# Moving the sizing of the FFN weights, their rounding and one routing step in a fused vision-transformer kernel on eight cores

## The chip, the cores and the metric

The kernel runs on one Trainium2 chip (trn2), on all eight of its cores. Each core computes four of the 32 images with the whole of the weights, and the cores exchange nothing. The metric is the device time of one execution in microseconds (us), which is that of the slowest core. A core has five engines with their own in-order instruction streams: PE (TensorE, matrix products), DVE (VectorE), ACT (ScalarE), POOL (GpSimd) and SP (SyncE, here only DMA issues). They meet at semaphores. The cores of a chip form two dies of four.

## The reference, cut to what matters

Patches of 16x16 pixels become 36 tokens an image with 192 values each; then come a first attention (relative positions), an expert layer, a second attention (rotary, causal, with sinks) and a quantised FFN, each added to the tokens after a layer norm. The parts that the change touches are these:

```python
# expert layer: 8 slots, 64 experts each, 4 of them chosen per token and slot
z = einsum('nd,sdr->nsr', xf, P)
scores = einsum('nsr,smr->nsm', z, C)
topv, topi = top_k(scores, 4)
w = softmax(topv)
h = gelu(einsum('nsr,nskrh->nskh', z, W1[topi]) + b1[topi])
yl = einsum('nskh,nskhr->nskr', h, W2[topi]) + b2[topi]
comb = einsum('nskr,nsk->nsr', yl, w)
out = gelu(comb @ G1 + g1b) @ G2 + g2b

# FFN: both weights are quantised to -1, 0, 1 in units of their mean size
scale = 1.0 / maximum(mean(abs(w)), 1e-5)
w_q = clip(round(w * scale), -1, 1) / scale
```

## The kernel before, in words

A core holds 144 tokens (4 images of 36), in two groups of 72 for everything that has tokens on partitions. Each engine's program is written out by hand in the order in which it runs, with a wait on a semaphore ahead of each step that needs another engine. There is no planner: what stands later in an engine's stream waits for all that stands before it.

**Loads.** SP and ACT issue them. SP's order is: two pieces of the input, `first`, `places0`, `keys0`, `w1`, `sums0`, `choice`, then nine transfers inside the core (`part_stacked`) which stack three bf16 parts of W1 by row into `w_stack` (the page names it `w_parts_by_row`) as soon as POOL has cut them, then `experts`, `w2` (the page's second `pack_w_f`), `ffn` and `attention1`. `ffn` holds both FFN weights in fp32 and their gains.

**First attention's tail.** PE spreads the softmax shares over the heads, ACT copies them (`share0`, one copy a group), DVE multiplies them into the sums, PE projects out and DVE forms `h1` and its layer norm (`norm1`): DVE takes the variance, ACT its root (`scalar_roots`, with its table loaded ahead by `preload(ACT.Sqrt, 7)`), DVE normalises, PE turns (L153), ACT copies. PE fills its waits with products of zeros, `stay_warm(n, bank)`, L590, 512 columns each.

**Routing.** PE forms z and the scores of both halves (4 slots each; `h` counts the halves). For each half DVE finds the 8 largest scores (`find_best`), subtracts the largest from the best four (`centre_best`, L1189, and a copy of them, L1191), ACT takes their exp, DVE sums and inverts them (`shares`, L1201 and L1203), DVE marks the chosen scores (`mark`, L1196) and forms the weights of all 64 experts, zero where not chosen (`weigh`, L1210, two operations). Beside it POOL subtracts the largest from all scores (`centre`, L1432), ACT takes their exp and POOL multiplies by the inverted sum (`share_out`, L1438). PE turns the weights (`turn_weights`, L777 and L784) and DVE and ACT copy them to `wt` (`weights_by_expert`, L581).

**The expert loop.** Every expert of every slot is computed: 128 units of 128 hidden rows by 144 tokens, in 22 sextets of six (the last has two). For sextet i PE does the first product into two of six PSUM banks (`first(i)`, L817), ACT the gelu in place (L1027), DVE multiplies by the weights and writes `hidden` (L1247), and PE does the second product four units at a time (`second(k)`, L836). PE's stream in lap i is `first(i + 3)`, which waits for DVE's product of sextet i, and then the `second` calls that sextet i completes. Sextets 0 to 10 belong to half 0, the rest, from within sextet 10 on, to half 1, whose weights are marked at lap 1 and weighed at lap 3 on DVE, turned on PE at laps 4 (`TURN_AT`, three heads) and 5 (the last head, which waits for ACT's copy of the three), and copied by ACT at laps 7 and 8.

**Sizes and rounding of the FFN weights.** In the same loop ACT adds up the absolute values of the weights in three pieces, after the gelus 3, 4 and 6 (`W_WITH`; L1044, `accum_out`; it writes to the tensor of the rounded weights, which is overwritten later). At lap 9 (`W_AT`) PE adds the three sums over the partitions with products by ones, one column each (L862; fp32, so six passes). At laps 10 and 11 DVE makes the two steps and their inverses (L1237, L1241). POOL waits for these (`w_scaled`) and scales and clips the weights (L1456, L1459) before it forms `hb2`; ACT rounds them to bf16 in the second attention and before the FFN.

## Time and profile before

| | |
|---|---|
| time, median of 3 runs | 116.98 us (116.72 to 117.52) |
| the profiled execution | 116.52 us |
| its spans, slowest and fastest core | 114.5 us (cores 2 and 5), 112.0 us (core 3) |
| busy on core 5: PE, DVE, ACT, POOL | 99.9, 68.6, 61.5, 32.3 us |
| products of zeros among PE's 99.9 us | 31.3 us, 119 instructions |
| granted clock, mean of each die | 0.985 and 0.982 |

The span runs from a core's first to its last instruction; the execution's own time lies some 2 us above the longest span. PE's busy time counts the products of zeros, so its share says little. All times in rows are counted from the start of that core's span. A core whose input landed later does everything later by as much, so stages are compared between cores by differences. PE's clock is granted at one of two levels, 1.2 and 2.4 GHz; 1.00 in a row is the upper one.

### The profile page before, as it was taken

Reading aid. Unit: us, or ns where it says so; the run is one execution under the profiler, and the core shown is the slowest. Engines: PE = TensorE matmul, PEld = TensorE weight load, DVE = VectorE, ACT = ScalarE, POOL = GpSimd, SP = SyncE. Lnnn points to the kernel's source line nnn. Section 1 sums busy time; section 2 is a strip of 40 time slices with the busy share of each in tenths; the row PEclk is TensorE's granted clock in tenths of the full one; section 3 lists DMA queues with packets and bytes.
Section 4 is the critical chain, followed back from the end, with each engine's and each line's share of the span. In section 5 each row is a group of like instructions: output and inputs, shape, how many; then the busy total and the mean of one; then the engine's idle time right before and its main releaser. Section 6 shows DMA issues by size and latency. Waiting matters only on the chain.

```text
span 114.5 us, 3073 instructions; the slowest of 8 cores (112.0 to 114.5 us)
## 1 busy us (share of the span) xinstructions
PE 99.9 (87%) x1301; PEld 64.0 (56%) x1301; DVE 68.6 (60%) x180; ACT 61.5 (54%) x111; POOL 32.3 (28%) x45
## 2 busy tenths in 40 slices
PE   1996999999999997949999799977699999979961
PEld 0444658777785454525576556624397688434430
DVE  5200530468426479699866499983722966875971
ACT  2200121347461756978798667926556476298620
POOL 4000029999940025665000089100300000003000
PEclk9999999999999999995589999999999999999997
DMA  3999994995979999960000000000000000000001
GB/s 67 237 259 239 385 354 161 258 236 119 265 178 248 349 318 296 323 229 3 6 0 0 6 0 0 6 0 0 0 0 0 6 6 6 3 0 0 0 0 39
DMA packets 3893, 13.16 MB, mean 115 GB/s; under 512 B 1080, under 2 KB 1736, under 8 KB 3368
## 3 DMA queue, kind: packets, MB, share of 16 engines
q1 hardware_dynamic: 3480, 11.86, 35.5%
q10 hardware_dynamic: 400, 1.11, 4.2%
q8 instruction: 10, 0.16, 0.6%
q14 instruction: 3, 0.02, 0.1%
HBM read 9.61 MB, written 0.11 MB: 85 GB/s over the span
## 4 chain that ended last, share of the span: by engine, by line
PE 58%; DVE 23%; DMA 7%; issue 4%; ACT 4%; SPq 0%; DVEq 0%
PE banks L590 11%; DMA x_and_tok_w<-in_emb_dram 7%; DVE hidden L1247 7%; PE banks L817 6%; PE banks L836 5%; PE banks L680 3%; PE banks L743 3%; PE banks L252 3%; PE banks L891 3%; PE banks L690 3%; PE banks L654 2%; PE banks L698 2%; PE banks L277 2%; PE banks L267 2%; PE banks L240 2%
## 5 line engine op out<-in xcount | busy, mean ns | idle before, releaser
L590 PE MATMUL banks<-zeros 128*128 128x512 bf16 x119 | 31.3, 396 | 2.3 <-DVE zeros L1121 2.3
L1247 DVE TENSOR_TENSOR hidden<-banks,weights_by_expert 128x864 f32<-128x864 f32 (+1 forms) x22 | 21.6, 1024 | 2.9 <-ACT banks L1027 2.7
L1027 ACT ACTIVATE banks<-banks 128x864 f32<-128x864 f32 (+1 forms) x22 | 18.6, 856 | 5.4 <-PE banks L817 5.3
L590 PEld LDWEIGHTS banks<-zeros 128*128 128x128 bf16 x119 | 11.2, 101 | 13.5 <-DVE zeros L1121 2.3
L817 PE MATMUL banks<-z_parts_by_row,w_parts_by_row 99*128 99x144 bf16 x128 | 13.2, 245 | 3.2 <-DVE hidden L1247 2.4
L817 PEld LDWEIGHTS banks<-z_parts_by_row,w_parts_by_row 99*128 99x128 bf16 x128 | 8.9, 105 | 9.2 <-DVE hidden L1247 4.0
L836 PE MATMUL banks<-hidden,pack_w_f 128*16 128x144 f32 x256 | 13.2, 313 | 0.3 <-DVE hidden L1247 0.3
L596 ACT ACT_TABLE_LOAD x8 | 10.3, 1283 | 2.2 <-issue 2.1
L147 ACT ACTIVATE ln_rstd<-ln_mean_var,pack_first_f 72x1 f32<-72x1 f32 x6 | 1.8, 294 | 14.3 <-DVE ln_mean_var L113 14.3
L1463 POOL TENSOR_TENSOR y_gained<-y,pack_ffn_f 72x512 f32<-72x512 f32 x1 | 1.3, 1266 | 23.5 <-DVE y L1360 23.5
L836 PEld LDWEIGHTS banks<-hidden,pack_w_f 128*16 128x16 f32 x256 | 5.5, 100 | 4.1 <-DVE hidden L1247 1.4
L1408 POOL CAST w_part<-pack_w_f 128x544 bf16<-128x544 f32 x4 | 2.4, 636 | 14.7 <-DMA pack_w_f<-in_pack_w_f_dram 14.7
L654 PE MATMUL banks<-x_and_tok_w 128*72 128x192 f32 x24 | 5.3, 363 | 1.2 <-DMA x_and_tok_w<-in_emb_dram 1.2
L1456 POOL TENSOR_SCALAR pack_ffn_f<-pack_ffn_f,w_inverse 96x2048 f32<-96x2048 f32 (+1 forms) x2 | 2.9, 1438 | 12.2 <-DVE w_inverse L1241 12.1
L1127 DVE TENSOR_TENSOR h<-banks,pack_first_f 72x192 f32<-72x192 f32 x2 | 0.7, 338 | 9.0 <-DMA pack_first_f<-in_pack_first_f_dram 9.0
L654 PEld LDWEIGHTS banks<-x_and_tok_w 128*72 128x72 f32 x24 | 3.8, 163 | 3.3 <-DMA x_and_tok_w<-in_emb_dram 2.2
L1423 POOL TENSOR_TENSOR w_part<-pack_w_f,w_part 128x544 bf16<-128x544 f32 x4 | 4.8, 1221 | 0.1
L1415 POOL TENSOR_TENSOR pack_w_f<-pack_w_f,w_part 128x544 f32<-128x544 f32 x4 | 4.7, 1217 | 0.0
L1432 POOL TENSOR_TENSOR expert_exp<-expert_scores,best 128x320 f32<-128x320 f32 x2 | 1.5, 746 | 9.6 <-ACT expert_scores L1008 9.6
L891 PE MATMUL banks<-xnT_and_ones,pack_attention_f 97*128 97x144 f32 x24 | 3.4, 291 | 0.9 <-DVE xnT_and_ones L176 0.9
L304 ACT ACTIVATE a_probs<-a_probs 128x432 f32<-128x432 f32 (+1 forms) x4 | 2.3, 574 | 3.2 <-DVE a_probs L298 3.2
L891 PEld LDWEIGHTS banks<-xnT_and_ones,pack_attention_f 97*128 97x128 f32 x24 | 3.0, 190 | 1.5 <-issue 1.0
(174 smaller groups left out, 172.6 us busy)
## 6 DMA issues: line engine op xcount, KB each, us to landing
w_parts_by_row<-w_part SPq DMA_DIRECT2D x6, 512.0 KB, 5.4
pack_ffn_f<-in_pack_ffn_f_dram SPq DMA_DIRECT2D x1, 1760.0 KB, 13.5
pack_attention_f<-in_pack_attention_f_dram SPq DMA_DIRECT2D x1, 1452.5 KB, 15.6
pack_w_f<-in_pack_w_f_dram SPq DMA_DIRECT2D x1, 1088.0 KB, 13.0
pack_w_f<-in_pack_w_f_dram SPq DMA_DIRECT2D x1, 1024.0 KB, 6.8
pack_sums_f<-in_pack_sums_f_dram SPq DMA_DIRECT2D x1, 800.0 KB, 15.3
pack_qkv_f<-in_pack_qkv_f_dram ACTq DMA_DIRECT2D x1, 576.0 KB, 10.8
pack_keys_f<-in_pack_keys_f_dram SPq DMA_DIRECT2D x1, 512.0 KB, 11.1
```

The source lines that it names most:

```text
L252: last = self.nc.tensor.transpose(out, pair, self.ident[:, :])
L590: nc.tensor.matmul(ps[:, bank, :], zeros[:, 0:128], zeros[:, :], start=True, stop=True)
L596: nc.scalar.activation(act_junk[0:1, column:column + 1], zeros[0:1, 0:1], function)
L654: last = nc.tensor.matmul(ps[0:GT, p, 0:E], emb[:, k, group(p)], emb[:, k, NT:NT + E], start=k == 0, stop=k == PK - 1)
L680: last = nc.tensor.matmul(ps[first_row:first_row + wide, bank, g * NT:(g + 1) * NT], held[w][:, a, g, :], xnT0[:, a, 0:NT], start=a == 0, ...
L817: last = nc.tensor.matmul(to[:, n // 3, n % 3 * NT:(n % 3 + 1) * NT], w_stack[:, s, c * 128:(c + 1) * 128], z_stack[:, s, :], start=True, ...
L836: last = nc.tensor.matmul(to[HP * j:HP * j + R_, :], held["W2"][:, u * R_:(u + 1) * R_], hidden[:, at_unit(u):at_unit(u) + NT], start=Fals ...
L891: last = nc.tensor.matmul(ps[:, bank, g * NT:(g + 1) * NT], held[w][:, a, g, :], xnT2[:, a, 0:NT], start=a == 0, stop=a == 1)
L1027: nc.scalar.activation(units, units, ACT.Gelu_apprx_tanh).then_inc(gelu_done, 1)
L1247: nc.vector.tensor_tensor(own.rearrange("p (b n) -> p b n", b=banks), units, weights_of(i).rearrange("p (b u) t -> p b (u t)", b=banks), A ...
L1415: last = nc.gpsimd.tensor_tensor(W1[:, cols], W1[:, cols], w1_parts[0][:, cols], ALU.subtract)
L1423: last = nc.gpsimd.tensor_tensor(w1_parts[2][:, cols], W1[:, cols], w1_parts[1][:, cols], ALU.subtract)
```

## The change

- `ffn` is issued by SP right behind `choice`, ahead of the stacking transfers; before, it stood behind `w2`.
- ACT sums the sizes in the first attention's tail: the `w_out` piece between the two copies of `share0`, the two `w_in` pieces behind `preload(ACT.Sqrt, 7)` and ahead of the roots of `norm1`. The order of the pieces is changed to match.
- PE's products by ones stand between the warm-up and the turns of `norm1`, with six products of zeros ahead of them instead of seven.
- DVE makes steps and inverses ahead of the copy of z.
- DVE's order in the routing: `find_best(1)` and `centre_best(1)` stand ahead of `shares(0)`.
- PE turns the last head of half 1 at lap 6 instead of 5, ACT copies it at lap 9 instead of 8.
- POOL waits for both `weigh` steps before it scales the FFN weights.

```diff
-W_PIECES, W_WITH, W_AT, TURN_AT = ((0, 0, 1024), (0, 1024, 2048), (1, 0, 768)), (3, 4, 6), 9, 4
+W_PIECES, TURN_AT = ((1, 0, 768), (0, 0, 1024), (0, 1024, 2048)), 4
...
-                for pack in ("places0", "keys0", "w1", "sums0", "choice"):
+                for pack in ("places0", "keys0", "w1", "sums0", "choice", "ffn"):
                     load(sp, pack)
...
                 load(sp, "w2")
-                load(sp, "ffn")
                 load(sp, "attention1")
...
                 await_pack(pe, "choice")
-                stay_warm(7, 7)
+                stay_warm(6, 7)
+                pe.wait_ge(w_measured, len(W_PIECES))
+                for n, (k, _, _) in enumerate(W_PIECES):
+                    last = nc.tensor.matmul(weight_total(k), all_ones[:, :], w_sums[:, n:n + 1], start=n == 0,
+                                            stop=n != 1, skip_group_check=True)
+                last.then_inc(w_totalled, 1)
                 for p in range(GROUPS):
                     norm1.tensor(pe, p)
...
-                    if i == TURN_AT + 1:
+                    if i == TURN_AT + 2:
                         pe.wait_ge(wt_copied[1], 1)
                         turn_weights(1, range(HH - 1, HH))
-                    if i == W_AT:
-                        pe.wait_ge(wt_copied[1], 2)
-                        pe.wait_ge(w_measured, len(W_PIECES))
-                        for n, (k, _, _) in enumerate(W_PIECES):
-                            last = nc.tensor.matmul(weight_total(k), all_ones[:, :], w_sums[:, n:n + 1], start=n == 0,
-                                                    stop=n > 0, skip_group_check=True)
-                        last.then_inc(w_totalled, 1)
...
+                def measure(n):
+                    k, lo, hi = W_PIECES[n]
+                    w, to = (ap[:].rearrange("p a n -> p (a n)")[:, lo:hi] for ap in (held[("w_in", "w_out")[k]], w_q[k]))
+                    nc.scalar.activation(to, w, ACT.Abs, accum_out=w_sums[0:w.shape[0], n:n + 1]).then_inc(w_measured, 1)
...
                     nc.scalar.copy(share0[:, p, :], ps[0:4 * HD, 4 + p, 0:HG * GT]).then_inc(share0_ready, 1)
+                    if p == 0:
+                        await_pack(act, "ffn")
+                        act.wait_ge(sums_cleared, 2)
+                        measure(0)
                 preload(ACT.Sqrt, 7)
+                measure(1)
+                measure(2)
...
-                    if i == TURN_AT + 4:
+                    if i == TURN_AT + 5:
                         act.wait_ge(wt_turned, 3)
                         copy_weights(nc.scalar.copy, 1, range(HH - 1, HH), range(2))
-                    if i == W_WITH[0]:
-                        await_pack(act, "ffn")
-                        act.wait_ge(sums_cleared, 2)
-                    if i in W_WITH:
-                        n = W_WITH.index(i)
...
                 dve.wait_ge(sentinels, 2)
+                dve.wait_ge(w_totalled, 1)
+                for k, size in enumerate((E * 2 * FF, E * FF)):
+                    nc.vector.tensor_scalar(w_step[:, k:k + 1], weight_total(k), 1.0 / size, Q_EPS,
+                                            ALU.mult, ALU.max).then_inc(w_scaled, 1)
+                dve.wait_ge(w_scaled, 2)
+                nc.vector.reciprocal(w_inv[:, :], w_step[:, :]).then_inc(w_scaled, 1)
...
                 find_best(0)
                 centre_best(0)
-                shares(0)
                 find_best(1)
                 centre_best(1)
+                shares(0)
                 mark(0)
...
-                    if i == W_AT + 1:
-                        dve.wait_ge(w_totalled, 1)
...
-                    if i == W_AT + 2:
-                        dve.wait_ge(w_scaled, 2)
-                        nc.vector.reciprocal(w_inv[:, :], w_step[:, :]).then_inc(w_scaled, 1)
...
                 pool.wait_ge(w_scaled, 3)
+                pool.wait_ge(weighed, HALVES)
```

## Rows read from the trace of the kernel before

**Rows 1.** The list of cores: span and mean granted TensorE clock

```profile
core 3: 112.0 us, clock 1.000
...
core 5: 114.5 us, clock 0.963
```

**Rows 2.** The chain of waits of core 2: start us, us, what

```profile
57.23 0.84 ACT w_out_rounded L1044 x2
```

**Rows 3.** The page of core 5, groups: xcount | busy us, mean ns | idle before

```profile
L1247 DVE TENSOR_TENSOR hidden<-banks,weights_by_expert 128x864 f32<-128x864 f32 (+1 forms) x22 | 21.6, 1024 | 2.9 <-ACT banks L1027 2.7
```

**Rows 4.** Core 2's timeline, DVE: start us, busy us, operation, idle before it

```profile
64.78 0.23 DVE L1237 TENSOR_SCALAR w_steps<-banks 128x1 f32<-128x1 f32 x2 [1.44 <-PE banks L862]
```

**Rows 5.** Core 3's timeline, PE's matmuls

```profile
55.64 0.55 PE L817 MATMUL banks<-z_parts_by_row,w_parts_by_row 99*128 99x144 bf16 x6
...
57.15 0.33 PE L777 MATMUL banks<-pack_first_f,weights_twice 128*128 128x128 f32 x1 [0.96 <-ACT weights_by_expert L581]
...
58.16 0.55 PE L817 MATMUL banks<-z_parts_by_row,w_parts_by_row 99*128 99x144 bf16 x6
...
60.10 0.55 PE L817 MATMUL banks<-z_parts_by_row,w_parts_by_row 99*128 99x144 bf16 x6
...
61.34 0.77 PE L862 MATMUL banks<-w_sums,all_ones 128*128 128x1 f32 x6
...
62.04 0.68 PE L836 MATMUL banks<-hidden,pack_w_f 128*16 128x144 f32 x16
...
63.48 0.55 PE L817 MATMUL banks<-z_parts_by_row,w_parts_by_row 99*128 99x144 bf16 x6 [0.75 <-DVE hidden L1247]
```

**Rows 6.** Core 5's timeline, PE's matmuls

```profile
58.90 0.55 PE L817 MATMUL banks<-z_parts_by_row,w_parts_by_row 99*128 99x144 bf16 x6
...
65.97 0.55 PE L817 MATMUL banks<-z_parts_by_row,w_parts_by_row 99*128 99x144 bf16 x6 [0.75 <-DVE hidden L1247]
```

**Rows 7.** The page of core 5, DMA issues: KB each, us to landing

```profile
pack_ffn_f<-in_pack_ffn_f_dram SPq DMA_DIRECT2D x1, 1760.0 KB, 13.5
```

**Rows 8.** Core 2 in windows of 1 us; last columns PE clock, DMA share, GB/s

```profile
19.00:20.00 1.00, 1.00 (x15) 0.85 (x14) 0.57 (x1) 0.00 (x0) 0.95 (x3) 1.00 0.30 111
35.00:36.00 1.00, 1.00 (x8) 0.86 (x7) 0.30 (x1) 0.00 (x0) 0.00 (x0) 1.00 0.42 117
46.00:47.00 1.00, 1.00 (x9) 0.47 (x7) 0.89 (x3) 0.98 (x2) 0.00 (x0) 1.00 1.07 298
```

**Rows 9.** Core 2's timeline, PE's matmuls

```profile
36.50 1.69 PE L590 MATMUL banks<-zeros 128*128 128x512 bf16 x7
...
38.16 0.33 PE L153 MATMUL banks<-pack_first_f,ln_xn 72*96 72x72 f32 x2
...
38.64 0.33 PE L153 MATMUL banks<-pack_first_f,ln_xn 72*96 72x72 f32 x2 [0.15 <-DVE ln_xn L119]
...
44.64 0.54 PE L817 MATMUL banks<-z_parts_by_row,w_parts_by_row 99*128 99x144 bf16 x6
```

**Rows 10.** Core 2's timeline, ACT in the first attention's tail

```profile
32.40 0.33 ACT L998 COPY share<-banks 64x216 f32<-64x216 f32 x1 [1.11 <-PE banks L277]
...
34.04 0.20 ACT L596 ACTIVATE act_junk<-zeros 1x1 f32<-1x1 bf16 x1
...
37.08 0.29 ACT L147 ACTIVATE ln_rstd<-ln_mean_var,pack_first_f 72x1 f32<-72x1 f32 x1 [2.83 <-DVE ln_mean_var L113]
```

**Rows 11.** Core 2's timeline, the routing

```profile
44.30 0.72 POOL L1438 TENSOR_TENSOR expert_exp<-expert_exp,exp_total 128x320 f32<-128x320 f32 x1 [0.58 <-ACT expert_exp L1022]
44.37 0.68 DVE L1189 TENSOR_TENSOR best_exp<-best 128x20 f32<-128x20 f32 x1
...
46.24 0.89 DVE L1210 SCALAR_TENSOR_TENSOR weights_twice<-scores_marked,expert_exp 128x320 f32<-128x320 f32 x2
46.25 1.28 ACT L1027 ACT_TABLE_LOAD   x1
...
48.23 1.06 DVE L581 COPY weights_by_expert<-banks 128x864 f32<-128x864 f32 x1 [0.80 <-PE banks L784]
```

More of the change, by code:

```diff
@@ L1033, in _ @@
                         copy_weights(nc.scalar.copy, 1, range(HH - 1), range(2))
-                    if i == TURN_AT + 4:
+                    if i == TURN_AT + 5:
                         act.wait_ge(wt_turned, 3)
                         copy_weights(nc.scalar.copy, 1, range(HH - 1, HH), range(2))
-                    if i == W_WITH[0]:
-                        await_pack(act, "ffn")
-                        act.wait_ge(sums_cleared, 2)
-                    if i in W_WITH:
-                        n = W_WITH.index(i)
-                        k, lo, hi = W_PIECES[n]
-                        w, to = (ap[:].rearrange("p a n -> p (a n)")[:, lo:hi] for ap in (held[("w_in", "w_out")[k]], w_q[k]))
-                        nc.scalar.activation(to, w, ACT.Abs, accum_out=w_sums[0:w.shape[0], n:n + 1]).then_inc(w_measured, 1)
                 act.wait_ge(g1_done, 1)
@@ L1233, in _ @@
                         dve.wait_ge(wt_copied[1], 2)
-                    if i == W_AT + 1:
-                        dve.wait_ge(w_totalled, 1)
-                        for k, size in enumerate((E * 2 * FF, E * FF)):
-                            nc.vector.tensor_scalar(w_step[:, k:k + 1], weight_total(k), 1.0 / size, Q_EPS,
-                                                    ALU.mult, ALU.max).then_inc(w_scaled, 1)
-                    if i == W_AT + 2:
-                        dve.wait_ge(w_scaled, 2)
-                        nc.vector.reciprocal(w_inv[:, :], w_step[:, :]).then_inc(w_scaled, 1)
                     if 6 * i >= HELD:
```

## The prediction

> **What bounds the kernel now.** I read the list of cores first, because the time is that of the slowest one: core 5, whose page is shown, needs 114.5 us [rows 1], and core 2 the same; I follow the stages on core 2 and compare the others with it. The whole profiled execution took 116.52 us, 2.0 us above that span and 0.46 us below the median of 116.98 us; I sum against 116.52 and carry the difference over to the median. Next the chain of waits of core 2: over the 22 sextets of the expert product it runs through DVE's `hidden`, PE and, once, the activation that sums a weight piece [rows 2]. The page's group of `hidden` products says how near that loop is to DVE's pace: 22 products, 21.6 us busy, and only 2.9 us idle just before them, 2.7 of it for ACT [rows 3]. The timeline of DVE adds what that group leaves out, because the idle time stands before another line: 1.44 us before the weight-step operation, released by PE's sum L862 [rows 4]. PE's own timeline on core 3, whose mean clock is 1.000 [rows 1], shows the other half [rows 5]. PE is in step with DVE: two laps without a stall, from 58.16 to 60.10, take 1.94 us, 0.97 each, and 22 DVE products in 21.6 us are 0.98 each. So neither engine can make up what it loses, and every stall of PE in this loop is a loss at its end.
>
> **The loop: what leaves it.** (a) The turn of the last head of half 1 stands one lap later on PE. Before, PE sat idle 0.96 us at 57.15 for ACT's copy of the first heads [rows 5]. That copy came late because ACT had the `w_out` sum, 0.84 us, in front of it [rows 2]. Both causes go: ACT has the copy done 0.8 us sooner and PE asks for it a lap (0.97 us) later. The turn's own work, some 0.4 us, stays. (b) L862 goes from the loop: it starts at 61.34 and the next product at 62.04, 0.70 us of PE. (c) DVE waits for L862 before product 10 and so PE waits for DVE at 63.48, 0.75 us idle [rows 5]. That wait and the small DVE operations behind it go with it. The sum on a core like 3 is 0.96 + 0.70 + 0.75 = 2.4 us. Following each lap through (first product of lap i+3 after `hidden` i, then ACT's gelu, then DVE) leaves PE contiguous from the first product of sextet 8 on, and one more small gap of 0.2 us near 64.5 closes as well: 2.6 us. The other two weight sums cost nothing now, since ACT finished them before PE delivered the next sextet; ACT becomes freer, but is not the bound. What is late next is PE itself, at 0.97 us a lap; more than 2.7 us cannot come out of this loop.
>
> **The same on a core with a lowered clock.** Core 5, mean clock 0.963 [rows 1], spent its low phase in this loop. Its first products of sextet 8 start at 58.90 and those of sextet 13 at 65.97, 7.07 us apart [rows 6], against 55.64 to 63.48, 7.84 us, on core 3 [rows 5]. It has 0.77 us less idle time to lose, because PE was behind anyway: 2.6 - 0.8 = 1.8 us. The slowest core sets the time, and which one has the long low phase is not mine to choose, so I take 2.2 us, the middle between 1.8 and 2.6, and keep both ends.
>
> **The load.** The FFN pack (1760 KB [rows 7]) is issued behind `choice` rather than behind `w2`, so on SP's queue it now stands ahead of nine stacking transfers, `experts` and `w2`. The early loads run out near 20 us: the DMA share in 19 to 20 is 0.30 [rows 8]. At 298 GB/s, the rate at 46 to 47 us when this pack moved before, it takes 6.0 us and lands near 26. ACT wants it at 31.3, after the first copy of the shares: 5 us in hand. Everything behind it is pushed back by at most 6.0 us. The last stacking transfer was through before the dip to a share of 0.42 at 35 to 36 [rows 8], so it lands by about 42, less whatever the idle share before that takes up. PE first uses the stack at 44.64 [rows 9]: 2.6 us in hand at worst. `w2` is wanted after 51 us and lands earlier than that; `attention1` no longer has FFN ahead of it after the stack and comes no later. Cost nothing; the cover is those 2.6 us, and beyond it each us costs one.
>
> **The sums in the tail.** ACT stands idle 1.11 us ahead of its second share copy at 32.40, so the first one ends near 31.3 [rows 10]. The `w_out` sum takes 0.84 us [rows 2] and a short read of its accumulator, so it ends near 32.3, in the gap. The Sqrt table load follows as before and its dummy activation ends at 34.24; two sums of 1024 columns instead of 768, by the ratio 1.1 us each and with their reads 1.2, end near 36.6; the first root is wanted at 37.08 [rows 10]. 0.4 us in hand. Abs needs no table of its own between Gelus in the trace before; under Exp and Sqrt I have no row. Should it reload under Sqrt, the cost would be up to two loads of 1.28 us, 2.6 us less the 0.4 in hand = 2.2 us. ACT's loads each stand at a change of Exp, Sqrt, Gelu or Silu only, never at a Copy or Identity, and Abs under Gelu behaves as those do, so I take zero. The Trainium skill, "ScalarE: Activation LUTs", section "Table sets: the hidden batching unit", says that cheap functions, abs among them, are in every set; by that the cost is zero, and the trace agrees for Gelu's set.
>
> PE: seven warm-up products start at 36.50 and the first turn of norm 1 starts at 38.16, the second at 38.64 [rows 9]. One warm-up less gives 1.69 / 7 = 0.24 us; L862 takes the 0.70 of above. So the first turn starts near 38.6, the second right behind at 38.75, where it stood at 38.64: 0.1 us on the path (between 0.1 and 0.5, the latter if nothing of it is absorbed). DVE's wait for the total stands ahead of the copy of z; the total is there near 38.6, while z is the product of the very turns that PE does next, so the steps, 0.23 us for the first two [rows 4], lie in idle time.
>
> **The routing order.** DVE now finds and centres half 1's best before the shares of half 0. Before, it stood still for ACT's small exp ahead of the shares, and the centring of half 1, only 20 elements a row, began at 44.37, just behind GpSimd's product of 44.30, and ended with it at 45.05, after 0.68 us [rows 11]. A held start explains that; unheld I put it at 0.2 us. After, the best of half 1 fills the wait (0.1 us gained) and the centring meets no GpSimd product (0.5 us gained), so the marking ends 0.6 us sooner, at 45.6. But GpSimd's product of half 0 now waits for the shares: 44.6 to 45.3, and its centring of half 1, as large, runs behind it to 46.05. The weighing takes two SBUF inputs like the operation that was held at 44.37, so I let it wait until 46.05, against 46.24 [rows 11]: 0.2 us gained. The Trainium skill, "SBUF — State Buffer", section "Who interferes with whom", says that a VectorE operation with two SBUF inputs blocks against a GpSimd one that reads SBUF; the row agrees. Without such a wait it would start at 45.6, 0.6 us sooner; but ACT's exp of half 1 waits for that same centring, 0.3 us later than before, and the Gelu table load of 46.25 (1.28 us) goes behind it: gelu 0 at 47.8, then ACT's copy of the last head, until near 49.05, against 49.3 for DVE's copy that starts at 48.23 [rows 11]. Product 0 needs both, so 0.2 us either way; bounds 0 and 0.5. GpSimd's rounding waits for both weighings, behind everything else that it has to do before `hb2`, and runs beside products that read PSUM, as it did. Nothing waits for it before the second attention.
>
> **The sum.** -2.2 - 0.2 + 0.1 = -2.3 us: the profiled execution 114.2, the median 116.98 - 2.3 = **114.7 us**. From the bounds alone: most -2.6 - 0.5 + 0.1 = -3.0, least -1.8 - 0 + 0.5 = -1.3.
>
> **Rivals.** (1) Clock: a core pays for a second low phase. Core 5's mean clock of 0.963 [rows 1] is 0.037 x 114.5 = 4.2 us of full-speed time missing; three sextets in hand, 2.9 us, take most of it, 1.3 us reach the end. If one more such phase falls on the slowest core, 114.7 + 1.3 = 116.0. For it: phases fall at different times on different cores; against: the loop becomes denser. Chance 0.12. (2) The stalls come back: the ring of three sextets meets another wait (the half-1 copy at product 10, the 8 extra products at sextet 14), and only L862's 0.70 us and part of the wait is saved: 1.0 us less 0.1, 116.1. For it: PE and DVE have equal pace and nothing spare; against: each wait, followed lap by lap, is met. Chance 0.10. (3) The other side: the stack lands late. PE's first product waits for all nine stacking transfers. It decides once FFN pushes them by over 8.6 us instead of 6.0; from a push of 11 the whole gain is used up, and at 13 the kernel is slower at 119. For it: the DMA share was 1.07 where the pack moved before [rows 8], so it shares nothing with a neighbour; against: the arithmetic above has 2.6 us spare. Chance 0.05. (4) The table reload of 2.2 us: 116.9. Chance 0.03. Forecast case: 0.70.
>
> **How the numbers follow.** The forecast spans 113.7 to 115.7; rivals 1 and 2 lie at 116.0 and 116.1, so the range goes to 116.3, and it starts at 113.5. 1% is 1.2 us and about what a measurement can tell here; faster by that means below 115.8. Forecast case and a third of rivals 1 and 2, and a gain above the bounds: 0.80; within 1%: 0.13; slower: 0.07.
>
> **What would show it.** Right: no idle time of DVE before its weight steps in the loop, none of PE before the last turn of half 1; sextet laps of 0.97 from sextet 8 on; the root of norm 1 no later against the attention's end; L862 ending near 38.6; centring of half 1 near 0.2 us; a weighing held by GpSimd. Wrong: PE's first expert product waiting for a DMA, more than nine table loads, or a slowest core with a longer low phase than core 5 has now.

## The result and the profile after

The changed kernel needs 121.08 us (median of 4 runs, 120.01 to 122.67) against 117.25 us (4 runs, 116.72 to 117.92) for the kernel before on the same chip: a ratio of 1.029, 95% interval 1.024 to 1.034. It is slower by 3.4 us by the ratio. In some executions the cores of a die run slower whatever the kernel; every ratio here leaves them out while the medians count them, so that quotients of medians can differ from the ratios. The prediction, 114.7 us with a range of 113.5 to 116.3, was wrong in its sign.

The profiled execution took 121.18 us. Its list of cores (span, mean granted TensorE clock) answers to [rows 1]:

```profile
core 2: 116.4 us, clock 0.969
core 3: 119.1 us, clock 0.957
```

Core 3, the fastest before at 112.0 us, is now the slowest. Its page names, in the groups (busy, mean ns, idle time just before them) and the queues:

```profile
q8 instruction: 10, 0.16, 0.6%
...
L1245 DVE TENSOR_TENSOR hidden<-banks,weights_by_expert 128x864 f32<-128x864 f32 (+1 forms) x22 | 21.3, 1024 | 0.9 <-ACT banks L1035 0.7
...
L267 PE MATMUL banks<-a_probs_by_key,va 36*32 36x36 f32 x192 | 2.9, 205 | 3.8 <-issue 3.8
```

The first thing to see is that the loop, the aim of most of the change, did what was forecast: DVE stands idle 0.9 us ahead of these products, where core 5 had 2.9 [rows 3] and core 3 itself 1.8. The second is the last line. The weighted sums of the first attention, which the change doesn't touch, have 3.8 us of idle time in front of them, and its releaser is "issue": PE waited for nothing that the profile shows. The third is the queue named "instruction": 10 packets, 0.16 MB, 16 KB each. It had 10 packets before, too.

**Where the time went.** The timeline of PE on core 3 in the first attention (start, busy, operation, idle before):

```profile
22.62 1.04 PE L240 MATMUL banks<-KT,QT 32*36 32x36 f32 x95 [0.19 <-DVE QT L1140]
26.18 0.19 PE L240 MATMUL banks<-KT,QT 32*36 32x36 f32 x1 [2.52 <-issue]
...
31.64 0.44 PE L267 MATMUL banks<-a_probs_by_key,va 36*32 36x36 f32 x26
35.91 0.58 PE L267 MATMUL banks<-a_probs_by_key,va 36*32 36x36 f32 x22 [3.82 <-issue]
```

The same two groups on the same core before, in one piece each:

```profile
21.52 1.06 PE L240 MATMUL banks<-KT,QT 32*36 32x36 f32 x96 [0.19 <-DVE QT L1140]
...
27.86 0.63 PE L267 MATMUL banks<-a_probs_by_key,va 36*32 36x36 f32 x48
```

PE stops in the middle of a group of equal products that wait for nothing: ahead of the last of 96, and ahead of the last 22 of 48. Those are the same two instructions on every core that stops; the first stop lasts 0.65 to 3.72 us on seven cores, the second 1.37 to 5.46 us on all eight. Before, only the second one existed, 0.95 us on core 0, 1.08 us on core 2 and 0.52 us on core 1. Core 3 in windows (busy time of PE, PEld, DVE, ACT, POOL; PE clock, DMA share, GB/s) shows what goes with it:

```profile
24.00:28.00 4.00, 1.82 (x34) 1.52 (x34) 1.56 (x3) 0.31 (x1) 3.86 (x6) 1.00 1.04 225
...
32.00:36.00 4.00, 0.18 (x15) 0.09 (x10) 0.44 (x2) 0.00 (x0) 1.32 (x2) 0.87 1.04 187
36.00:40.00 4.00, 4.00 (x52) 3.92 (x52) 0.39 (x1) 1.83 (x5) 0.00 (x0) 0.50 1.05 215
```

Every engine but POOL empties while PE stands, the DMA share stays above 1, and PE, idle for nearly four microseconds, then runs the next four at a granted clock of 0.50, its lower level of 1.2 GHz. `hidden` of sextet 0 starts at 56.50 instead of 47.41, 9.1 us later. Of these 1.1 us were there already at L240 (this core's input landed later), and the two stops make 6.3 us; for the 1.7 us that are left the rows show the low clock behind the second stop. So the stops cost more than they last. From that sextet to sextet 15 it then takes 17.34 us instead of 20.13, and the span ends 7.1 us later.

**Who held the instructions.** The queues of core 2 in a window of 0.25 us tell when an instruction packet moved. In 23.00 to 23.25, and in 32.25 to 32.50, each time the first such window of that packet:

```profile
q8 instruction: 1, 0.02, 22.0%
...
q8 instruction: 1, 0.02, 35.8%
```

And core 2's PE resumes at:

```profile
25.46 0.19 PE L240 MATMUL banks<-KT,QT 32*36 32x36 f32 x1 [2.29 <-issue]
...
35.29 0.39 PE L267 MATMUL banks<-a_probs_by_key,va 36*32 36x36 f32 x22 [2.47 <-issue]
```

Before, on core 2, the packet moved from 27.25 on and PE resumed 2.8 us later:

```profile
30.01 0.39 PE L267 MATMUL banks<-a_probs_by_key,va 36*32 36x36 f32 x22 [1.08 <-issue]
```

On core 2 each stop ends 2.5 to 3.0 us after a packet began to move (25.46 - 23.0, 35.29 - 32.25). On core 3 it is 2.7 and 3.4 us (packets from 23.50 and 32.50 on). Between the two stops core 2 has 124 products and as many weight loads in the trace, some 250 instructions; 16 KB over 250 is about 65 bytes each. That is an estimate from those rows. Over the whole kernel the page counts 1300 products and 1300 weight loads, which is a little over ten times 250, and the queue has ten packets. The Trainium skill, "Runtime: NRT & Kernel Launch", section "Instruction fetch mechanics", has the same sizes: blocks of 16 KiB, 256 instructions, which the sequencer fetches over a DMA queue of its own while it runs the block before. It also calls the cost of crossing a block "mostly hidden"; here it is not, once the DMA engines have a long line.

### The profile page after: what moved, and what is told of

The parts are those of the page before. It is cut to its first block, busy times and chain, and to the rows that moved or that the text cites. A ratio compares the mean times of both kernels' runs of the same rounds, so it can differ in the third digit from the quotient of the medians.

```text
span 119.1 us, 3070 instructions; the slowest of 8 cores (115.4 to 119.1 us)
## 1 busy us (share of the span) xinstructions
PE 100.0 (84%) x1300; PEld 64.8 (54%) x1300; DVE 68.5 (58%) x180; ACT 61.2 (51%) x111; POOL 31.5 (26%) x45
## 4 chain that ended last, share of the span: by engine, by line
PE 60%; DVE 16%; issue 9%; DMA 7%; ACT 5%; POOL 1%; SPq 0%; DVEq 0%; POOLq 0%
PE banks L590 15%; DVE hidden L1245 7%; DMA x_and_tok_w<-in_emb_dram 7%; PE banks L840 5%; PE banks L821 4%; PE banks L679 3%; PE banks L742 3%; PE banks L252 3%; PE banks L888 3%; PE banks L689 3%; PE banks L277 3%; PE banks L697 3%; PE banks L653 2%; PE banks L267 2%; PE banks L240 2%
## 5 line engine op out<-in xcount | busy, mean ns | idle before, releaser
L590 PE MATMUL banks<-zeros 128*128 128x512 bf16 x118 | 32.5, 409 | 2.3 <-DVE zeros L1121 2.3
L821 PE MATMUL banks<-z_parts_by_row,w_parts_by_row 99*128 99x144 bf16 x128 | 11.6, 227 | 2.5 <-DVE hidden L1245 2.5
L840 PE MATMUL banks<-hidden,pack_w_f 128*16 128x144 f32 x256 | 12.0, 290 | 0.3 <-DVE hidden L1245 0.3
L821 PEld LDWEIGHTS banks<-z_parts_by_row,w_parts_by_row 99*128 99x128 bf16 x128 | 8.0, 98 | 7.5 <-DVE hidden L1245 3.8
L267 PE MATMUL banks<-a_probs_by_key,va 36*32 36x36 f32 x192 | 2.9, 205 | 3.8 <-issue 3.8
L1395 POOL TENSOR_TENSOR h_and_bias<-h,bp_times_rezero 72x384 f32<-72x384 f32 x1 | 1.0, 989 | 16.9 <-DVE h L1255 16.9
L295 DVE TENSOR_REDUCE a_row_max<-banks 128x12 f32<-128x432 f32 (+1 forms) x4 | 2.4, 609 | 4.8 <-PE banks L240 4.8
L267 PEld LDWEIGHTS banks<-a_probs_by_key,va 36*32 36x32 f32 x192 | 2.3, 112 | 4.7 <-issue 4.5
```

Of the source, the lines that this page charges most:

```text
L267: last = self.nc.tensor.matmul(out, self.va[row:row + TOK, p * PER + bb, 2 * g + jj, :], self.pt[p][row:row + TOK, 2 * g + jj, QW * bb:QW ...
L590: nc.tensor.matmul(ps[:, bank, :], zeros[:, 0:128], zeros[:, :], start=True, stop=True)
L821: last = nc.tensor.matmul(to[:, n // 3, n % 3 * NT:(n % 3 + 1) * NT], w_stack[:, s, c * 128:(c + 1) * 128], z_stack[:, s, :], start=True, ...
L840: last = nc.tensor.matmul(to[HP * j:HP * j + R_, :], held["W2"][:, u * R_:(u + 1) * R_], hidden[:, at_unit(u):at_unit(u) + NT], start=Fals ...
```

## Experiments

**Undo all but the load, and the load alone.** The early load in the kernel before, nothing else:

```diff
-                for pack in ("places0", "keys0", "w1", "sums0", "choice"):
+                for pack in ("places0", "keys0", "w1", "sums0", "choice", "ffn"):
...
-                load(sp, "ffn")
```

> The kernel before with one edit: the FFN load is issued behind the choice pack, as in the change; sums, rounding and routing order stay where they were. Theory (the load starves PE of instructions: its stream comes over the same DMA engines and waits behind the FFN pack): slower than the kernel before by 3.5 to 6 us, with the same idle times of PE marked issue, 1 to 3 us within the scores product and 2 to 5 us within the weighted sums of the first attention, and nothing waiting for a data transfer. Rival (the sums on ACT, PE and DVE in the attention's tail cost the time, or waits for the FFN pack do): within 1 us of the kernel before, and no idle time marked issue above 1.5 us.

Measured 122.32 us (121.64 to 122.71) against 117.01; ratio 1.043 (1.035 to 1.052). The theory held, in size too. All eight cores stop at one of the two points or at both, and nowhere else; core 1:

```profile
27.14 0.21 PE L240 MATMUL banks<-KT,QT 32*36 32x36 f32 x1 [4.33 <-issue]
...
36.72 0.39 PE L267 MATMUL banks<-a_probs_by_key,va 36*32 36x36 f32 x22 [0.82 <-issue]
```

Here "stop" is idle time of PE over 0.6 us with releaser "issue". The load alone loses 5.1 us (0.0434 x 117.01), though no engine waits for it. Then everything but the load. The FFN weights are not there yet when ACT makes its sums, so ACT adds up as many elements of the routing weights C instead; the FFN is then rounded in wrong units, with the same steps in the same places:

```diff
-                for pack in ("places0", "keys0", "w1", "sums0", "choice", "ffn"):
+                for pack in ("places0", "keys0", "w1", "sums0", "choice"):
...
                 load(sp, "w2")
+                load(sp, "ffn")
...
-                    w, to = (ap[:].rearrange("p a n -> p (a n)")[:, lo:hi] for ap in (held[("w_in", "w_out")[k]], w_q[k]))
+                    to = w_q[k][:].rearrange("p a n -> p (a n)")[:, lo:hi].rearrange("p (r n) -> p r n", r=2)
+                    w = spread(held["C"][0:(EC, 128)[k], 0:(hi - lo) // 2], 1, 2)
...
-                        await_pack(act, "ffn")
+                        await_pack(act, "choice")
...
                 pool.wait_ge(weighed, HALVES)
+                await_pack(pool, "ffn")
```

> The changed kernel with the FFN load put back behind w2. So that the sums can stay in the attention's tail, ACT adds up as many elements of the scores' weights C (read twice over) instead of the FFN weights, which changes the steps and with them the FFN's result; POOL waits for the FFN weights themselves. Theory (the whole loss is the early load, which starves PE of its own instructions at two fixed points; all other parts do what was forecast): PE's idle times before its last of 96 L240 products and before the last 22 of L267 are again at most 1.1 us on any core, and the time is 116.98 - 2.3 = 114.7 us (113.5 to 115.8), ratio 0.97 to 0.99. Rival (the moved sums themselves hold up the attention's tail): the two stalls are gone and still the time is not under 116.5 us, with norm 1's turn more than 1 us later against the second share copy than before.

Measured 114.07 us (113.72 to 115.14) against 117.79; ratio 0.978 (0.968 to 0.987). Two cores keep a stop of 1.3 us at the second point, six have none over 0.6 us. The forecast of the prediction, 114.7, is about what the change does without its load. The two effects multiplied (1.043 x 0.978 = 1.020) leave the changed kernel's 1.029 within what their intervals allow. On core 2 the steps in the tail and the routing:

```profile
29.69 0.84 ACT L988 ACTIVATE w_out_rounded<-pack_choice_f 128x768 bf16<-128x768 f32 x1
...
31.47 0.33 ACT L1002 COPY share<-banks 64x216 f32<-64x216 f32 x1 [0.85 <-PE banks L277]
...
36.16 0.29 ACT L147 ACTIVATE ln_rstd<-ln_mean_var,pack_first_f 72x1 f32<-72x1 f32 x1 [0.76 <-DVE ln_mean_var L113]
...
44.97 0.47 ACT L1032 ACTIVATE expert_exp<-expert_exp 128x320 f32<-128x320 f32 x1 [1.11 <-POOL expert_exp L1432]
```

The sum fits into the gap between the two share copies, and after the other two sums ACT still waits 0.76 us for DVE before the first root. The last line belongs to the routing: ACT waits 1.1 us for POOL's centring of half 1, and the Gelu table load stands behind it. That is what is late next there.

**The routing order alone.**

```diff
                 centre_best(0)
-                shares(0)
                 find_best(1)
                 centre_best(1)
+                shares(0)
```

> The kernel before with only the routing order of the change: half 1's best found and centred ahead of the shares of half 0. My working: the centring falls from 0.68 to about 0.2 us, the marking ends 0.6 us sooner, but the weighing is held by GpSimd's centring of half 1, so product 0 of the loop starts 0.2 us sooner relative to the first find_best; time 0 to 0.5 us less than before. Rival (GpSimd's chain, now later, sets it): product 0 starts no sooner or later, time the same or up to 0.5 us more.

Measured 116.77 us (115.99 to 125.26) against 117.01; ratio 0.993 (0.988 to 0.998). On core 1, whose mean clock was 0.996, DVE and POOL:

```profile
42.51 0.18 DVE L1189 TENSOR_TENSOR best_exp<-best 128x20 f32<-128x20 f32 x1
...
43.90 0.73 POOL L1432 TENSOR_TENSOR expert_exp<-expert_scores,best 128x320 f32<-128x320 f32 x1
...
44.14 1.24 DVE L1210 SCALAR_TENSOR_TENSOR weights_twice<-scores_marked,expert_exp 128x320 f32<-128x320 f32 x2
```

The centring of half 1 takes 0.18 us where it took 0.68 [rows 11]; the weighing is the one that meets POOL now, 1.24 us for its two operations instead of 0.89. From the first `find_best` to `hidden` of sextet 0 it takes 6.87 us (40.80 to 47.67) instead of 7.24 on the same core (40.72 to 47.96): 0.37 us.

**Is it the instruction count?** The early load, and eight narrow products of zeros (32 columns) in a wait that PE has for its input anyway, near 8 us:

```diff
...
+                        if p == GROUPS - 1 and k == 1:
+                            for _ in range(8):
+                                nc.tensor.matmul(ps[:, 7, 0:32], zeros[:, 0:128], zeros[:, 0:32], start=True, stop=True)
```

> The load-only kernel with eight narrow products of zeros (32 columns) added on PE in its wait for the third piece of the input, ahead of everything that stalled. If PE waits for its own instruction stream, which comes in blocks of fixed size, both stalls sit at fixed counts of instructions: they move eight products earlier in the program, the one in the weighted sums from 22 products left of that line to 30, the one in the scores from the last product of the line to the ninth from the end. Rival (a semaphore or a tile that is late there): both stay at the same product of the same line.

One execution, 123.71 us. Core 7:

```profile
22.05 0.97 PE L240 MATMUL banks<-KT,QT 32*36 32x36 f32 x87 [0.19 <-DVE QT L1142]
23.58 0.28 PE L240 MATMUL banks<-KT,QT 32*36 32x36 f32 x9 [0.56 <-issue]
...
29.17 0.38 PE L267 MATMUL banks<-a_probs_by_key,va 36*32 36x36 f32 x18
32.55 0.46 PE L267 MATMUL banks<-a_probs_by_key,va 36*32 36x36 f32 x30 [3.01 <-issue]
```

On all eight cores the second stop has moved from "22 left" to "30 left", eight products earlier for eight products more. Nothing that the product reads or waits for can do that; a boundary in the stream of instructions does. The first stop moved by as much where it is left, on core 7 alone: 0.56 us, ahead of the last 9 of L240 instead of the last 1. On the other seven cores L240 runs in one piece, its packet having come in time (from 20 us on, on cores 1 and 2); why, was not tested. The time isn't read: core 4 alone, at a mean clock of 0.926, makes it.

**Half the load.** In the kernel before, half of the pack's columns early:

```diff
...
+                def ffn_columns(lo, hi):
+                    tile, src = tiles["ffn"][0]
+                    sp.dma_start(tile[:, lo:hi], src[:, lo:hi]).then_inc(loaded["ffn"], 16)
+                ffn_columns(0, 1760)
...
-                load(sp, "ffn")
+                ffn_columns(1760, 3520)
```

> The kernel before with only half of the FFN pack's columns (880 KB) issued behind `choice`, the other half where it was. The whole pack early cost 5.3 us. Theory (the stalls follow from how long the engines stay full, so from the bytes): about half the loss, 1.5 to 4 us, 118.5 to 121, with both stalls present and shorter. Rival (a threshold: the dip in the DMA share near 20 to 22 us must be kept and half the pack fits into it): no stall above 1.1 us, 116.5 to 117.5.

Measured 122.78 us (120.78 to 125.54) against 117.79; ratio 1.041 (1.024 to 1.058). The rival missed, and the theory, half the loss with both stops shorter, is not borne out. The stops at the first point are shorter than with the whole pack (0.3 to 1.7 us against 1.7 to 4.3 where there is one), those at the second are not (2.1 to 3.5 us on seven cores, against 0.8 to 4.4 on five). Core 1 ran at a mean clock of 0.928 here; cores 4 to 7 alone say the same (0.3 to 1.5 us against 1.7 to 3.1, and 2.7 to 3.5 against 1.4 to 2.4). So there is no free half. Whether the loss goes with the bytes can't be read: its interval, 2.7 to 6.8 us, holds both half and all of 5.1.

**The load without a line behind it.** In the changed kernel SP waits: for `choice` only, then also for the FFN load ahead of the stacking, then in halves.

```diff
+                await_pack(sp, "choice")
                 load(sp, "ffn")
```

> The changed kernel, but SP waits until `choice` has landed before it issues the FFN load, so this load is never queued together with the earlier ones. Theory (PE's instruction fetches wait behind whatever keeps the 16 DMA engines full when they are due): the engines are still full from the FFN load on until the stack and w2 are through, so stalls of 1 to 4 us stay at least at the second point (before the last 22 of L267), perhaps smaller at the first one; 117.5 to 121 us. Rival (what counts is the depth of what was queued ahead on SP's one queue before the fetch was due): with the pause both stalls fall to at most 1.1 us and the time to 114.7 us, unless ACT waits for the pack at its first sum.

```diff
+                await_pack(sp, "choice")
                 load(sp, "ffn")
+                await_pack(sp, "ffn")
```

> The changed kernel, but SP waits for `choice` ahead of the FFN load and for the FFN load ahead of the stacking transfers; it has the chip's DMA engines for itself. Theory (a fetch of PE's instructions stands in line behind the bytes that are queued when PE asks for it): at most 1760 KB are in line, some 6 us at 298 GB/s, against 7 to 8 us from crossing to packet in the changed kernel; the stall at the first point goes, the second stays with 0 to 2 us; 115 to 117.5 us. Rival (what counts is only that the engines are busy at that moment): stalls as with the wait for `choice` alone, 1 to 3.5 us at the second point, 117.5 to 119, the stack being later besides.

```diff
...
+                await_pack(sp, "choice")
+                tile, src = tiles["ffn"][0]
+                for n in range(2):
+                    cols = slice(1760 * n, 1760 * (n + 1))
+                    sp.dma_start(tile[:, cols], src[:, cols]).then_inc(loaded["ffn"], 16)
+                    sp.wait_ge(loaded["ffn"], 16 * (n + 1))
```

> As the one before, with the FFN load in two halves of 880 KB, the second issued when the first has landed: at most 880 KB, some 3 us, are in line before a fetch until the stack is issued. Theory: no stall over 1.1 us at either point, 114.3 to 115.5 us if the pack still lands before ACT's first sum near 31; each us that it lands later costs one. Rival (busy engines): as with the whole load alone, no better than 117.5.

Measured 117.70 us (ratio 1.006, 1.000 to 1.013), 118.61 us (1.013, 1.005 to 1.021) and 120.80 us (1.030, 1.023 to 1.037). As totals all three speak for the view that busy engines are what counts: the first lies in its range of 117.5 to 121 and 3 us above the rival's 114.7, and the other two miss the 115 to 117.5 and the 114.3 to 115.5 of the theory that a fetch waits for the bytes ahead of it. The traces say more. For core 2 the table has the time at which PE enters the block that begins at L240's last product (the group's start and 0.95 us, or where it resumes; 0.95 us is an estimate for 95 of the 96 products, which take 1.06), and the window of 0.25 us in which the next packet begins to move. PE needs that block 5.8 us after it entered this one (22.7 to 28.5 where nothing stops it):

| kernel | PE enters the block | packet moves | later by | stop at the second point |
|---|---|---|---|---|
| before | 23.1 | 27.25 | 4.2 | 1.08 |
| changed | 25.5 | 32.25 | 6.8 | 2.47 |
| `choice` awaited | 22.7 | 29.25 | 6.5 | 3.27 |
| FFN load awaited too | 22.7 | 26.00 | 3.3 | none |
| FFN in halves | 22.7 | 26.00 | 3.3 | none |

With `choice` awaited no core stops at the first point any more, and six stop at the second, 1.0 to 3.5 us; with the FFN load alone on the DMA engines three cores of eight stop at the second, 1.0 to 1.3 us; in halves, none stops at either. That the packet comes at the end of the line can be seen where the line is short. Core 2 with the FFN load awaited, in windows of 1 us (the last two columns are DMA share and GB/s):

```profile
24.00:25.00 1.00, 0.84 (x12) 0.45 (x9) 0.97 (x3) 0.87 (x2) 1.00 (x2) 1.00 0.95 408
25.00:26.00 1.00, 1.00 (x9) 0.64 (x8) 0.75 (x2) 0.77 (x3) 1.00 (x3) 1.00 0.43 183
26.00:27.00 1.00, 1.00 (x33) 0.83 (x36) 0.93 (x3) 0.45 (x2) 0.92 (x2) 1.00 0.06 16
```

The load's bytes are through by 25.7, and the packet moves at 26.00. That the engines are busy when PE enters the block, at 22.7, isn't what counts. The same core with `choice` awaited, and with the FFN load in halves, in the microsecond in which it enters:

```profile
22.00:23.00 1.00, 1.00 (x99) 0.96 (x76) 0.13 (x1) 0.69 (x1) 1.00 (x2) 1.00 0.00 0
```

```profile
22.00:23.00 1.00, 1.00 (x95) 0.96 (x72) 0.16 (x1) 0.66 (x1) 1.00 (x2) 1.00 0.10 14
```

The engines stand still or nearly so. The load is issued (at 20.8) and its bytes are yet to come, and the packet moves 6.5 and 3.3 us later all the same; in halves again at 26.00, when the first half is through. In the kernel before the share likewise drops to 0.42 in the microsecond in which its packet moves. So in the short lines the packet came at the end of what was queued. In the longer one with `choice` awaited it moved at 29.25, when the large packets of the FFN load were nearly through (they end by 30.25) and those of the stack were not. So it isn't shown that a packet waits for everything in line.

What took the gain away is the price of holding the transfers back. Core 2's first expert product in the last two kernels:

```profile
47.78 1.62 PE L824 MATMUL banks<-z_parts_by_row,w_parts_by_row 99*128 99x144 bf16 x12 [4.54 <-DMA w_parts_by_row<-w_part]
```

```profile
50.30 1.62 PE L827 MATMUL banks<-z_parts_by_row,w_parts_by_row 99*128 99x144 bf16 x12 [6.86 <-DMA w_parts_by_row<-w_part]
```

The stack lands 4.5 and 6.9 us after PE is ready for it (2.3 to 5.3 and 5.3 to 6.9 us over the cores; with `choice` awaited 0.2 to 1.2 us on six of them): rival 3 of the prediction, which the changed kernel itself doesn't show. In halves the pack is late as well. Five cores wait for it ahead of the `w_out` sum, 0.8 to 2.7 us; core 2:

```profile
31.28 0.84 ACT L992 ACTIVATE w_out_rounded<-pack_ffn_f 128x768 bf16<-128x768 f32 x1 [1.50 <-DMA pack_ffn_f<-in_pack_ffn_f_dram]
```

**The loop's gain without the early load.** Two versions on the kernel before, both with the new routing order, the turn and the copy of the last head one lap later, and the `w_out` sum behind gelu 11:

```diff
-W_PIECES, W_WITH, W_AT, TURN_AT = ((0, 0, 1024), (0, 1024, 2048), (1, 0, 768)), (3, 4, 6), 9, 4
+W_PIECES, W_WITH, TURN_AT = ((0, 0, 1024), (0, 1024, 2048), (1, 0, 768)), (3, 4, 11), 4
...
-                    if i == TURN_AT + 1:
+                    if i == TURN_AT + 2:
...
-                    if i == TURN_AT + 4:
+                    if i == TURN_AT + 5:
```

In the first, PE's total stands behind the loop's last product and DVE's steps behind the copy of `combined`.

> An own version on the kernel before, with no load moved: the w_out sum stands behind gelu 11 instead of 6; PE's total over partitions stands behind the loop's last second product, DVE's steps behind the copy of `combined`; last head of half 1 turned at lap 6 and copied at lap 9; routing order of the change. Theory (the loop pays for the stall at the last head's turn, for L862 and for DVE's wait, 2.4 us in sum, and these go without an early load): hidden(0) to hidden(15) takes 18.0 to 18.4 us instead of 20.1 to 20.8, 0.1 us is paid back for L862 behind the loop, the routing gives 0.4: 114.3 us (113.5 to 115.2). Rival (POOL, which now scales and clips the FFN weights behind the loop instead of beside it, holds up ACT's rounding or DVE's layer norm): second attention up to 2 us longer, 115.5 to 117.

Measured 118.38 us (118.0 to 118.7) against 117.79; ratio 1.013 (1.005 to 1.021). The loop does as wanted, 17.60 us from `hidden` 0 to `hidden` 15 on cores 0, 3 and 5, less than the 18.0 to 18.4 forecast. But POOL's rounding now runs beside norm 2. Core 5, DVE, POOL and PE:

```profile
75.75 1.89 POOL L1455 TENSOR_SCALAR pack_ffn_f<-pack_ffn_f 96x2048 f32<-96x2048 f32 x1
...
76.67 1.09 DVE L119 TENSOR_SCALAR ln_xn<-h,ln_mean_var,ln_rstd 72x192 f32<-72x192 f32 x1
...
77.86 0.89 DVE L119 TENSOR_SCALAR ln_xn<-h,ln_mean_var,ln_rstd 72x192 f32<-72x192 f32 x1
...
80.00 4.36 PE L889 MATMUL banks<-xnT_and_ones,pack_attention_f 97*128 97x144 f32 x20 [0.86 <-DVE xnT_and_ones L176]
```

So the rival held, at more than its price. DVE's two normalisations run beside POOL's operations and take 1.1 us more in sum than in the version below (1.09 + 0.89 against 0.48 + 0.37). PE waits for each, and then the 20 products of L889 take 3.5 to 5.1 us on six of the eight cores, against 2.69 on seven of eight before. They run at a lowered clock. Core 5 in windows:

```profile
76.00:80.00 4.00, 1.82 (x13) 0.92 (x12) 3.23 (x8) 2.41 (x7) 3.74 (x4) 1.00 0.00 0
80.00:84.00 4.00, 4.00 (x19) 4.00 (x20) 0.61 (x1) 0.99 (x1) 0.63 (x1) 0.57 0.00 0
```

PE is busy 1.82 of four microseconds, and in the next four the granted clock is 0.57, so for most of them the lower of its levels.

In the second version only PE's total moves, from lap 9 to lap 12, and DVE reads it at lap 15, so that POOL stays beside the loop:

```diff
-                    if i == W_AT:
-                        pe.wait_ge(wt_copied[1], 2)
+                    if i == 12:
...
-                    if i == W_AT + 1:
+                    if i == 15:
...
-                    if i == W_AT + 2:
+                    if i == 16:
```

> The kernel before with the routing order of the change, the last head's turn and copy one lap later each, the w_out sum behind gelu 11, PE's total at lap 12 instead of 9 and DVE's steps at laps 15 and 16: the rounding on POOL stays beside the loop. Theory (POOL's rounding beside norm 2 is what took v1's gain away, by holding DVE's L119 for 1.1 us and giving PE the time to fall to its lower clock): L119 is back at 0.4 to 0.5 us each, the loop from hidden(0) to hidden(15) takes 18.2 to 18.8 us (0.7 us of PE's total is still in it), the routing gives 0.4: 114.8 us (113.8 to 115.8). Rival (v1 lost by the later sums or by the clock alone, which falls in the second attention whatever POOL does): L119 short and still 116.5 to 118.5.

Measured 114.47 us (113.91 to 114.70) against 116.99; ratio 0.978 (0.970 to 0.985). The theory held: it beats both kernels and moves no load. Core 1:

```profile
62.68 2.98 DVE L1246 TENSOR_TENSOR hidden<-banks,weights_by_expert 128x864 f32<-128x864 f32 x3 [0.56 <-ACT banks L1026]
...
65.58 0.21 DVE L1236 TENSOR_SCALAR w_steps<-banks 128x1 f32<-128x1 f32 x2
...
76.92 0.48 DVE L119 TENSOR_SCALAR ln_xn<-h,ln_mean_var,ln_rstd 72x192 f32<-72x192 f32 x1
```

No idle time stands before the steps where 1.44 us stood [rows 4], and L119 is short again. The 20 products behind it take 2.69 us on all eight cores. The first row is what the `w_out` sum behind gelu 11 costs: DVE waits 0.56 us for ACT. Two cores whose clock fell within the loop, 2 and 4, need 19.76 us for it, and core 2 is the slowest of this execution.

All kernels side by side; the time is the median, the rest is from the profiled executions:

| kernel | time | `hidden` 0 starts, median of cores | 0 to 15, at full clock |
|---|---|---|---|
| before | 116.98 | 48.4 | 20.13 |
| changed | 121.08 | 54.5 | 17.34 |
| load alone | 122.32 | 53.8 | 20.13 |
| all but the load | 114.07 | 48.1 | 17.35 |
| routing order alone | 116.77 | 48.3 | 20.13 |
| load, eight more products | 123.71 | 52.0 | 20.13 |
| half the load | 122.78 | 52.6 | 20.13 |
| `choice` awaited | 117.70 | 51.3 | 17.35 |
| FFN load awaited too | 118.61 | 53.3 | 17.35 |
| FFN in halves | 120.80 | 55.4 | 17.35 |
| sums spread, total behind the loop | 118.38 | 48.1 | 17.60 |
| sums spread, total at lap 12 | 114.47 | 48.1 | 17.73 |

## Why the prediction was wrong

**The step that failed** is "The load ... Cost nothing". It asked only who reads what the DMA engines carry, and followed the stack, `w2` and `attention1`. It took no account of PE's own instructions, which pass the same engines. The load alone costs 5.1 us; the changed kernel loses 3.4. The trace of before had the sign of it: two cores stood 0.95 and 1.08 us at L267 with releaser "issue", and the page listed the ten packets. I had no rival for it.

**Smaller errors in the same step.** The pack was to land near 26; on core 2 it was issued at 6.5 and took 24.4 us, so it landed at 30.9. I read the share of 0.30 at 19 to 20 [rows 8] as the end of the early traffic; but the stacking transfers are issued from 20 us on (19 before), and the pack shared the engines with them. Of the 5 us in hand before ACT wants it at 31.3, 0.4 were left. ACT was not held: behind PE's stops its `w_out` sum starts at 36.47, and no wait for a DMA is shown ahead of it. The range has a slip of its own: from its sum the lower end is 116.98 - 3.0 = 114.0 us, where the prediction writes 113.7.

**The loop** held: forecast -2.6 us at full clock, measured -2.79 (20.13 to 17.34). Core 3's row for the last head's turn shows no wait and a lap is 0.97 us:

```profile
66.21 0.28 PE L781 MATMUL banks<-pack_first_f,weights_twice 128*128 128x128 f32 x1
...
66.92 0.55 PE L821 MATMUL banks<-z_parts_by_row,w_parts_by_row 99*128 99x144 bf16 x6
...
68.86 0.55 PE L821 MATMUL banks<-z_parts_by_row,w_parts_by_row 99*128 99x144 bf16 x6
```

Rival 2, a returning stall, didn't occur. The lower end, 1.8 us on a core with its low phase in the loop, was too low: such cores took 20.6 to 21.4 us before and take 18.0 now. The last two versions add a size. From `hidden` 0 to the end of the last product the loop takes 26.41 us before, 23.62 changed, 23.82 with the total behind the loop and 24.27 with it at lap 12. So 0.45 us is what PE's total and DVE's steps cost together where nobody waits for them; the prediction took 0.70 us of PE for the total, besides DVE's wait.

**The routing** held in its mechanism but for one step and was nearly twice as large: 0.37 us instead of 0.2, within 0 and 0.5. Centring of half 1: 0.18 us, forecast 0.2. The weighing meets POOL's second centring, as forecast, but it isn't kept waiting to its end: it starts beside it and is drawn out, 1.23 us for two operations instead of 0.89. The changed kernel's core 2 shows the same as the routing alone:

```profile
50.40 0.73 POOL L1430 TENSOR_TENSOR expert_exp<-expert_scores,best 128x320 f32<-128x320 f32 x1
50.65 1.23 DVE L1216 SCALAR_TENSOR_TENSOR weights_twice<-scores_marked,expert_exp 128x320 f32<-128x320 f32 x2
```

**The sums in the tail** held. From the second share copy to the first `find_best` core 2 takes 9.63 us (37.68 to 47.31) against 9.70 (32.40 to 42.10): -0.1 us where +0.1 was forecast. There are ten table loads, as before; the prediction counted nine. None was added: rival 4 didn't occur, and Abs under Exp and under Sqrt needs none.

**Rival 1**, a second low phase, did come, but as a consequence: PE falls to 1.2 GHz behind its stops (on cores 1, 3, 5 and 6 the granted clock is 0.50 for four whole microseconds there), and cores 0, 1 and 2 have another low phase in the loop. **Rival 3**, the stack, decides only in the kernels that hold it back.

**What stays open.** That PE asks for a block when it enters the one before is argued, from five intervals of one core; no run moved the request by itself. How much of a long line a packet waits for is open too. On other cores the interval is shorter, 2.5 us on core 3 before (22.5 to 25.0). Why half the load costs nearly as much as the whole, and why the first stop all but vanished with the eight extra products, isn't settled. With `choice` awaited the start of `hidden` 0 spreads over 5 us between cores (48.0 to 53.2), as their stops do; what makes the line longer on one core than on another wasn't tried.

## What to carry to other kernels

A load that nobody waits for can still cost: PE's instructions come over the same DMA engines, a block at a time, and a long line ahead of a block stopped PE here, which has 2600 products and weight loads in its stream where DVE has 180 instructions. In a profile, look for idle time with releaser "issue" in the middle of a group of equal instructions, at the same instruction on every core, and look at the DMA share there. Before a load is moved earlier for a step's sake, try to move only the step: here the same gain, 2.2%, was to be had with the routing order and six steps moved to other laps of the loop.

## What the runs showed of the hardware

- PE's instructions arrive in packets of 16 KB, by the rows some 250 instructions. On core 2 a packet began to move 3.3 us after PE entered the block before, with only the FFN load in line, 4.2 us after it in the kernel before, 6.5 to 6.8 us with the full line. PE resumed 2.5 to 3.0 us after that on core 2, 3.4 us on core 3.
- Idle DMA engines at the moment when PE enters a block did not help (share 0.00 and 0.10) where a load was already issued.
- Eight more products and their weight loads moved the second stop by exactly eight products on all eight cores, and the first on the one core that kept it.
- The four microseconds after a stop of 3.82 us ran at a granted clock of 0.50.
- GpSimd's scaling and clipping in SBUF drew out VectorE's normalisation of a 72x192 SBUF tensor from 0.48 to 1.09 us and from 0.37 to 0.89, while the loop's products, which read their large input from PSUM, ran beside the same GpSimd work at no more than 1.06 us each.
